# Layer 2 of a graph network: the scatter turned round, the gathered rows multiplied by the identity, and two node phases rearranged

## What was changed

1. Layer 2: `edge_terms` leaves the group's PSUM sum open after the edge and destination terms and adds the gathered rows by a matmul with the identity as the moving operand; there are two such banks, and ScalarE copies the finished sum to `z`. The transposes and VectorE's add go. The scatter takes the form that layers 3 and 4 have: the message is the stationary operand, the result is already feature by node, and two banks alternate; the copy and flips of the window go, and the per-head weight sums come from eight narrow matmuls.
2. Layers 2 to 4: the logits of the lanes and the running maxima stay in PSUM, in part, and one bank holds the transposed weights in place of two.
3. `setup_phase` and `norm0_phase` are one `first_phase`: x is loaded first, the constants are loaded through GpSimd's queue, and the normalisation of x is issued ahead of the index work, its stages skewed over chunks.
4. `norm1_phase` runs its stages skewed over four chunks instead of in pairs of chunks.

```diff
 def edge_terms(g):
     k = g.slot(AHEAD)
-    pe.wait_ge(s.gathered[g.slot(AROUND)], g.uses(AROUND, 16 * TPG))
-    wait_past(pe, s.rows_out, g, 1, 0)
-    settle(pe)
-    for b in range(TPG):
-        last = pe.transpose(rows_bank[:, piece(b)], rows[:, g.slot(AROUND), b, :], sb.ident)
-    last.then_inc(s.rows_T, 1)
-    wait_past(pe, s.z, g, 1, 0)
+    bank = term_bank[g.slot(2)]
+    wait_past(pe, s.z, g, 1, -1)
 ...
-    pe.matmul(term_bank, sb.L2_We, attrs[:, k], start=True, stop=False)
-    pe.matmul(term_bank, dst_rows[side(g), k], onehotT[side(g), pair(g)], start=False, stop=True).then_inc(s.edge_term, 1)
+    settle(pe)
+    pe.matmul(bank, sb.L2_We, attrs[:, k], start=True, stop=False)
+    pe.matmul(bank, dst_rows[side(g), k], onehotT[side(g), pair(g)], start=False, stop=False)
+    pe.wait_ge(s.gathered[g.slot(AROUND)], g.uses(AROUND, 16 * TPG))
+    settle(pe)
+    for b in range(TPG):
+        last = pe.matmul(bank[:, piece(b)], rows[:, g.slot(AROUND), b, :], sb.ident, start=False, stop=b == TPG - 1)
+    last.then_inc(s.edge_term, 1)
 ...
-def scatter(g):      # layer 2 alone
-    ...
-        last = pe.matmul(window_bank, onehot[:, k, b], message[:, g.slot(2), b, :], start=b == 0, stop=b == TPG - 1)
-def flip_window(g):
-    ...
-    pe.transpose(window_T[0][:, 0:W], window[:, 0:D], sb.ident[0:W, 0:W])
-    pe.transpose(window_T[0][0:H, P:P + W], window[:, D:D + H], sb.ident[0:W, 0:W]).then_inc(s.window_T, 1)
-def scatter_T(g):    # layers 3 and 4
+def scatter(g):      # layers 2, 3 and 4
     k, q, j = g.slot(4), g.half(), g.slot(BATCH)
     bank = window_T[g.slot(2)]
 ...
     for b in range(TPG):
         pe.matmul(bank[0:H, P:P + W], weights[:, q, b, j::BATCH], onehot[:, k, b], start=b == 0, stop=b == TPG - 1)
 ...
-        last = pe.matmul(bank[:, 0:W], message[:, g.slot(4), b, :], onehot[:, k, b], start=b == 0, stop=b == TPG - 1)
+        last = pe.matmul(bank[:, 0:W], message[:, g.slot(2 if full else 4), b, :], onehot[:, k, b], start=b == 0, stop=b == TPG - 1)
 ...
 # ScalarE, layer 2: copies of the weight columns and of the window go
-    act.activation(z[:, g.slot(2)], rows_bank, ACT.Copy).then_inc(s.rows_out, 1)
+    act.activation(z[:, g.slot(2)], term_bank[g.slot(2)], ACT.Copy).then_inc(s.z, 1)
 # VectorE, layer 2
-    v.tensor_tensor(z[:, g.slot(2)], term_bank, z[:, g.slot(2)], ALU.add).then_inc(s.z, 1)
 # VectorE, lane scratch; highest and logits are PSUM banks
-    v.tensor_tensor_scan(running, starts[:, 0:GE], lanes, NEG, ALU.add, ALU.max).then_inc(s.running, 1)
+    v.tensor_tensor_scan(highest, starts[:, 0:GE], logits, NEG, ALU.add, ALU.max).then_inc(s.running, 1)
 # norm1_phase (likewise for the other engines)
-    chunks(nc, v, [plus_h, to_x, statistics, lambda c: norm.scale_shift(v, c)])
+    skewed(nc, v, 4, [(2, 0.0, lambda c: norm.scale_shift(v, c)), (1, 0.4, to_x), (1, 1.1, statistics), (0, 3.0, plus_h)])
 # first_phase, VectorE: ahead of the index work
+    skewed(nc, v, 3, [(1, 0.0, lambda c: norm.scale_shift(v, c)), (0, 0.4, statistics), (2, 2.4, rows_out)])
-        setup_phase(nc, io, sb)
-        norm0_phase(nc, io, sb)
+        first_phase(nc, io, sb)
```

More of the change, by code:

```diff
@@ L463, in node_phase, with first_phase, tile @@
     return tile
-def norm0_phase(nc, io, sb):
-    s = sems(nc, "norm0", ln=2, root=2, h=2, transposed=2, kept=2, rows=2, stored=2)
-    with ExitStack() as ctx:
-        tile = node_phase(nc, "norm0", ctx)
+def first_phase(nc, io, sb):
+    s = sems(nc, "setup", "loaded", "prep_loaded", "relative", "starts", "starts_stored", "masked", "folded", "fold_copied",
+             "widest", "widest_T", "narrow", "att", "inside", "cont", "behind",
+             "norm_loaded", "x_first", "x_rest", ln=2, root=2, h=2, transposed=2, kept=2, rows=2, stored=2)
+    x_blocks = io.x.rearrange("(b p) f -> p b f", p=P)
+    loads = [
+        (sb.sources, io.sources), (sb.chunk_ends, io.chunk_ends), (sb.lane_mask, io.lane_mask), (sb.lane_head, io.lane_head),
+        (sb.lane_expand8, io.lane_expand8), (sb.lane_expand4, io.lane_expand4), (sb.ones, io.ones_lanes),
+        (sb.iota, io.iota), (sb.mask4, io.mask4),
+        (sb.expand8, io.expand8), (sb.expand4, io.expand4), (sb.ones_row, io.ones_row),
+        (sb.window_row, io.window),
+        (sb.L0_We, io.L0_We), (sb.L0_W1, io.L0_W1), (sb.L0_W2, io.L0_W2),
+        (sb.L0_b1, io.L0_b1), (sb.L0_b2, io.L0_b2), (sb.L0_gamma, io.L0_gamma), (sb.L0_beta, io.L0_beta),
+        (sb.L0_eps, io.L0_eps.partition_broadcast(P)),
+        (sb.L1_W[:, 0, :], io.L1_WT[0:D]), (sb.L1_W[:, 1, :], io.L1_WT[D:2 * D]),
+        (sb.L1_b, io.L1_b),
+        (sb.L2_Wlr[:, 0:D], io.L2_Wl), (sb.L2_Wlr[:, D:2 * D], io.L2_Wr), (sb.L2_We, io.L2_We),
+        (sb.L2_blr[:, 0:D], io.L2_bl.partition_broadcast(P)), (sb.L2_blr[:, D:2 * D], io.L2_br.partition_broadcast(P)),
+        (sb.L2_att, io.L2_att.partition_broadcast(P)), (sb.L2_batt, io.L2_batt.partition_broadcast(P)),
+        (sb.L2_W1, io.L2_W1), (sb.L2_b1, io.L2_b1),
+        (sb.L2_W2, io.L2_W2.rearrange("(q p) f -> p q f", p=P)), (sb.L2_b2, io.L2_b2),
+        (sb.L2_g1, io.L2_g1.partition_broadcast(P)), (sb.L2_be1, io.L2_be1.partition_broadcast(P)),
+        (sb.L2_g2, io.L2_g2.partition_broadcast(P)), (sb.L2_be2, io.L2_be2.partition_broadcast(P)),
+        (sb.L3_W1x[:, 0:D], io.L3_W1), (sb.L3_W2x[:, 0:D], io.L3_W2),
+        (sb.L3_b1, io.L3_b1.partition_broadcast(P)), (sb.L3_b2, io.L3_b2.partition_broadcast(P)),
+    ]
+    with ExitStack() as ctx:
+        def tile(name, shape, dt=F32):
+            return ctx.enter_context(nc.sbuf_tensor(f"setup_{name}", shape, dt))[:]
+        dst_of = tile("dst_of", [P, T], I32)
+        window_all = tile("window_all", [P, T], I32)
+        here = tile("here", [P, T], I32)
+        before = tile("before", [P, T], I32)
+        starts = tile("starts", [P, T])
+        rel_tile = tile("rel_tile", [P, T])
+        tail = tile("tail", [1, 1])
+        group_dst = tile("group_dst", [PAIRS, 2, GE], I32)
+        group_before = tile("group_before", [PAIRS, 2], I32)
+        cont = tile("cont", [PAIRS, 2, GE])
+        last_dst = tile("last_dst", [8, G], I32)
+        before_dst = tile("before_dst", [8, G], I32)
+        head_mask = tile("head_mask", [P, 8])
+        att = tile("att", [P, 1])
+        w1t = tile("w1t", [P, D])
+        w2t = tile("w2t", [P, D])
+        att1 = tile("att1", [P, 2])
+        att2 = tile("att2", [P, 2])
+        fold1 = tile("fold1", [P, 8])
+        widest = tile("widest", [P, 1])
+        widest_all = tile("widest_all", [1, 1])
+        behind = tile("behind", [1, CHECKS])
+        too_late = tile("too_late", [1, 1])
+        psum = sb.psum
@@ L496, in keep, with _, statistics, rows_out @@
                     act.activation(sb.hT[:, nodes_of(c)], bank[k], ACT.Copy).then_inc(s.kept[k], 1)
-                chunks(nc, act, [lambda c: norm.take_root(act, c), normalise, keep])
+                skewed(nc, act, 3, [(1, 0.0, normalise), (2, 2.0, keep), (0, 2.6, lambda c: norm.take_root(act, c))])
+            @block.vector
+            def _(v):
+                v.memset(tail, NEG).then_inc(s.starts, 1)
+                v.memset(sb.att8, 0.0).then_inc(s.att, 1)
+                def statistics(c):
+                    if c.i is None and c.base == 0:
+                        v.wait_ge(s.x_first, 16)
+                        v.wait_ge(s.norm_loaded, 32)
+                    if c.i is None and c.base == STATIC - 1:
+                        v.wait_ge(s.x_rest, 16)
+                    norm.statistics(v, c, blocks_of(sb, c), s.h)
+                def rows_out(c):
+                    k = c.slot(2)
+                    v.wait_ge(s.h[k], c.nth())
+                    freed(v, s.stored, c, 16)
+                    v.tensor_tensor(rows[:, k], h[:, k], sb.L0_be.unsqueeze(1).broadcast_to([P, TPG, D]), ALU.add).then_inc(s.rows[k], 1)
+                skewed(nc, v, 3, [(1, 0.0, lambda c: norm.scale_shift(v, c)), (0, 0.4, statistics), (2, 2.4, rows_out)])
+                v.wait_ge(s.prep_loaded, 16 * 14)
+                v.tensor_tensor(cont, group_dst, group_before.unsqueeze(2).broadcast_to([PAIRS, 2, GE]), ALU.not_equal).then_inc(s.inside, 1)
+                v.tensor_tensor(sb.inside, last_dst, before_dst, ALU.not_equal).then_inc(s.inside, 1)
+                v.tensor_tensor(rel_tile, dst_of, window_all, ALU.subtract).then_inc(s.relative, 1)
+                v.tensor_tensor(sb.rel_group.rearrange("p (g t) -> p g t", t=TPG), dst_of.rearrange("p (g t) -> p g t", t=TPG),
+                                window_all[:, 0:T:TPG].unsqueeze(2).broadcast_to([P, G, TPG]), ALU.subtract).then_inc(s.relative, 1)
+                v.tensor_tensor(starts, here, before, ALU.not_equal).then_inc(s.relative, 1)
+                v.wait_ge(s.inside, 2)
+                v.tensor_scalar(cont, cont, NEG, None, ALU.mult).then_inc(s.cont, 1)
+                v.tensor_scalar(sb.inside, sb.inside, NEG, None, ALU.mult).then_inc(s.inside, 1)
+                v.wait_ge(s.att, 1)
```

(106 more changed lines are left out.)

208 lines of the change are left out of this document (56 added, 152 removed).

## The computation

```python
h = maximum(layernorm(x), 0)
x = x + L0(h, edge_attr_64)        # relu(h[src] + ea @ We + be), segment sum, MLP, batch norm, relu, + h
h = maximum(layernorm(x), 0)
x = x + L1(h)                      # mean of neighbours, linear, relu
h = maximum(layernorm(x), 0)       # layer 2, 8 heads:
xl, xr = h @ W_l + b_l, h @ W_r + b_r
m = leaky_relu(xl[src] + xr[dst] + edge_attr_128 @ W_e, 0.2)
logits = einsum('eho,ho->eh', m, att)
alpha = exp(logits - segment_max(logits, dst)[dst])   # divided by its segment sum
out = segment_sum(xl[src] * alpha[:, :, None], dst)
# layers 3 and 4 (two GAT convolutions, 4 heads and 1): logits = a_src[src] + a_dst[dst]
```

## Baseline

| | before |
|---|---|
| median of three runs | 7453.26 us (7452.09 to 7484.18) |
| the profiled execution, time / span | 7454.8 / 7453.1 us |
| mean granted TensorE clock | 0.758 |
| busy, share of span: TensorE / weight loads | 64% / 44% |
| busy: VectorE / ScalarE / GpSimd | 36% / 16% / 55% |
| memory traffic | 90 GB/s over the span |

### One profiled run, no edit

The page is one execution under the profiler, slowest core; times in us unless marked ns, Lnnn a source line. Parts: engine busy times, 40 slices in busy tenths (PEclk is TensorE's granted clock), DMA queues, the critical chain, the costliest instruction groups (busy, mean ns, idle before and its releaser), DMA issues. The chain is left out here.

```text
span 7453.1 us, 90352 instructions
## 1 busy us (share of the span) xinstructions
PE 4783.2 (64%) x21959; PEld 3276.2 (44%) x21959; DVE 2694.4 (36%) x8261; ACT 1209.8 (16%) x3182; POOL 4073.4 (55%) x4164
## 2 busy tenths in 40 slices
PE   1576766635555565888888874676666636666666
PEld 1465666524444453333333332454444424444444
DVE  2122222310111112555555564344444424444444
ACT  1011111211111111222222254011111100010101
POOL 3666666156656653666666503565555446655553
PEclk9999999999555555899899887556666656566666
DMA  3233333133333332444444412343333323333332
GB/s 103 80 89 84 89 89 85 51 108 94 91 88 89 93 90 67 124 126 129 125 126 128 124 28 48 82 90 86 85 85 85 81 59 83 87 82 83 82 81 64
DMA packets 561926, 663.96 MB, mean 89 GB/s; under 512 B 197148, under 2 KB 392732, under 8 KB 560781
## 3 DMA queue, kind: packets, MB, share of 16 engines
q1 hardware_dynamic: 428493, 385.34, 17.8%
q0 software_dynamic: 133120, 275.45, 16.8%
HBM read 580.95 MB, written 86.19 MB: 90 GB/s over the span
## 5 line engine op out<-in xcount | busy, mean ns | idle before, releaser
L1781 POOL DMA_INDIRECT soft_rows<-table,sources x2496 | 2495.1, 1000 | 2094.8 <-issue 1171.1
L1412 POOL DMA_INDIRECT sum_rows<-table,sources x832 | 785.5, 944 | 653.5 <-issue 401.8
L1078 POOL DMA_INDIRECT term_rows<-table,sources x832 | 792.6, 953 | 550.0 <-issue 339.2
L1912 PE MATMUL psum<-soft_onehot,soft_message 128*128 128x64 f32 x3328 | 701.8, 380 | 517.1 <-DVE soft_message L2054 475.8
L1912 PEld LDWEIGHTS psum<-soft_onehot,soft_message 128*128 128x128 f32 x3328 | 637.7, 286 | 604.5 <-issue 597.3
L1109 PE MATMUL psum<-term_onehot,term_term 128*128 128x64 f32 x1664 | 406.7, 426 | 444.6 <-DVE sums L1161 349.0
L1109 PEld LDWEIGHTS psum<-term_onehot,term_term 128*128 128x128 f32 x1664 | 370.2, 327 | 493.4 <-issue 493.2
L1155 DVE TENSOR_TENSOR term_term<-psum,term_rows 128x512 f32<-128x512 f32 x208 | 143.3, 689 | 1010.9 <-remote 756.0
L1454 PE MATMUL psum<-sum_onehot,sum_rows 128*128 128x64 f32 x1664 | 351.0, 385 | 235.1 <-DVE weight_sums L1495 109.0
L2005 DVE TENSOR_TENSOR sums<-sums,psum 128x64 f32 x624 | 136.8, 219 | 1007.7 <-DMA adst<-ffn_rows 340.7
L1454 PEld LDWEIGHTS psum<-sum_onehot,sum_rows 128*128 128x128 f32 x1664 | 346.9, 305 | 261.9 <-issue 255.3
(11 more groups left out here) (241 smaller groups left out, 6797.2 us busy)
## 6 DMA issues: line engine op xcount, KB each, us to landing
soft_onehotT<-onehotsT SPq DMA_DIRECT2D x312, 256.0 KB
soft_onehot<-onehots SPq DMA_DIRECT2D x624, 128.0 KB
soft_attrs<-in_ea128T SPq DMA_DIRECT2D x208, 256.0 KB
soft_rows<-table,sources POOLq DMA_INDIRECT x2496
term_attrs<-in_ea64T SPq DMA_DIRECT2D x208, 128.0 KB
onehots<-term_onehot SPq DMA_DIRECT2D x208, 128.0 KB
sum_onehot<-onehots SPq DMA_DIRECT2D x208, 128.0 KB
onehotsT<-sum_flat SPq DMA_DIRECT2D x208, 128.0 KB
```

The costliest lines, as they stand in the source:

```text
L1078: pool.indirect_dma_start(rows[:, k, t, :], None, io.table0[0:NCH * CN], bass.IndirectOffsetOnAxis(sb.sources[:, g * TPG + t:g * TPG + t + ...
L1412: pool.indirect_dma_start(rows[:, k, t, :], None, io.table1[0:NCH * CN], bass.IndirectOffsetOnAxis(sb.sources[:, g * TPG + t:g * TPG + t + ...
L1781: pool.indirect_dma_start(rows[:, k, t, :], None, table[0:NCH * CN], bass.IndirectOffsetOnAxis(sb.sources[:, g * TPG + t:g * TPG + t + 1], ...
L1912: last = pe.matmul(bank[:, 0:W], message[:, g.slot(4), b, :], onehot[:, k, b], start=b == 0, stop=b == TPG - 1)
```

## Forecast, written ahead of the run

The prediction took TensorE with its waits to bound layer 2's sweep, the largest place of the change. It summed 7453 - 50 (layer 2) - 25 (first phase) - 25 (normalisation before layer 1) = 7353 us, and predicted 7355 us, range 7240 to 7440.

## On the chip

Slower: a run takes 0.87% more time than it did.

| | before | after |
|---|---|---|
| median, ten runs each | 7462.2 us (7444.98 to 7493.28) | 7531.37 us (7508.62 to 7540.25) |
| ratio, 95% interval | | 1.0087 (1.007 to 1.0105) |
| the profiled execution, time / span | 7454.8 / 7453.1 us | 7528.7 / 7526.0 us |
| busy: TensorE / weight loads / VectorE | 64 / 44 / 36% | 66 / 46 / 34% |
| mean granted TensorE clock | 0.758 | 0.756 |

What follows compares the result with a forecast made beforehand.

Steps and rivals of the forecast that it cites:

- 100 us gain: Whole kernel: 7453 less 50, 25 and 25 gives 7353 us; faster by over 0.5% was given 0.78.
- TensorE with its waits bounds layer 2: Layer 2 attention sweep: 6.71 us a group, TensorE busy 5.62 us of it at mean clock 0.91.
- about 0.5 us more work a group: Layer 2, TensorE: loses 0.74, 1.20, 0.51 us (transposes, scatter, flips); gains 1.10, 0.61, 1.2 (turned scatter, weight matmuls, identity passes).
- the waits go: Layer 2: 0.61 us a group ahead of flips and part of 0.43 ahead of scatter vanish; net about -0.25 us a group.
- The lane scratch of layers 3 and 4 in PSUM is worth nothing: Layers 3 and 4: lane scratch moves to PSUM at equal instruction counts, put at nothing.
- The merged first phase and the skewed phase before layer 1 save 25 us each: Ahead of layer 1: overlapping two serial phases saves about 25 us; skewing the 95 us normalisation's stages about 25 us.
- The strongest way to a slower kernel: Layer 2: window waits move to the message, added passes run slow (turned scatter 1.94 us, not 1.10): about 7670 us.
- +34 for -50: Layer 2 scatter and gather: forecast net about -0.25 us a group, times 208 groups, -50 us.

## Looking back

### Why the prediction of a 100 us gain was wrong

The kernel became slower by 0.9% (7531.37 against 7462.2 us) where 1.3% faster was forecast. **The main cause is the gathered rows multiplied by the identity in layer 2: with the four transposes and VectorE's add put back, the changed kernel took 7431.04 us on a chip where before takes 7472.35 us, a ratio of 0.9938 for 1.0087, so this part alone costs 111 us.** The eight identity passes hold TensorE for 1.09 us of each group where the transposes held it for 0.49. The second cause is the lane scratch and the single bank of transposed weights in PSUM, 62 us, of which most lies in layer 2, where the forecast had no term for it. Each part of the forecast in turn:

- *TensorE with its waits bounds layer 2.* Right. It is idle for 0.70 us of a group of 7.35 us after the change, and what the identity passes add to it, 0.55 us a group, is paid in full.
- *It gets about 0.5 us more work a group.* This term was mis-sized, and it is the step that failed first. The sum itself gives 0.46 us from its terms. It was summed from busy times, which count the overlap of one run of matmuls with the next. From start to start the transposes held the engine 0.49 us, not 0.74, and the two flips 0.26 us, not 0.51, while the new passes, put at 1.10, 0.61 and 1.2 us, hold it 1.04, 0.55 and 1.09; together they hold it 2.68 us where the old forms held it 1.82. The steady step grew by 0.86 us, and TensorE's busy time by 1.03 us a group (5.62 to 6.65).
- *In exchange the waits go: 0.61 us ahead of the flips and part of the 0.43 us ahead of the scatter.* Right in kind for the scatter, wrong for the gather. With equal work, which the sum had for the scatter (1.71 us on both sides), 0.61 us x 208 would be 127 us. The turned scatter is worth 67 to 77 us, measured twice (with the old one put back alone the kernel took 7610.52 us, ratio 1.0177), though it is 0.26 us more work a group. The identity passes bought no idle time in sum: it was 0.71 us a group without them and 0.70 us with them. The wait ahead of the scatter, of which a part was to go with VectorE's add of 0.67 us, was 0.32 us a group with the add and 0.33 without it. Beside the turned scatter the add did hold TensorE up, for 0.26 us ahead of the next edge term; that wait went, and 0.22 us came back as a wait for ScalarE's exponentials. Net idle time gave 0.39 us a group against 1.03 us of busy time: 0.64 us x 208 = 133 us, and layer 2 took 127.8 us longer, the lane scratch included.
- *The lane scratch of layers 3 and 4 in PSUM is worth nothing, as the instruction counts stay.* Nearly right where it was said, wrong where it was left out: the move in layer 2 has no term in the sum. With scatter and gather both as before, the lane scratch in PSUM (the logits of the lanes and their running maxima) and the single bank of transposed weights cost 62 us (7503.81 against 7442.07 us on one chip, ratios 1.0047 and 0.9961). In their traces 49.5 us of it lie in layer 2 and 9.6 us in layers 3 and 4. With the running maxima of layer 2 in SBUF again and scanned from there, the kernel was 3 us above the one with the whole sweep as before; with two places for the transposed weights, and the maxima in PSUM, it was 26 us above. So either edit alone takes away more than half, the maxima the larger part, and the two shares add up to more than the whole. The kernel with the maxima in SBUF still has the two lane banks and their waits, so these alone are not the cost. How it comes about is open: the scans take 1.21 us in either place, and the difference appears as idle TensorE (1.28 for 1.12 us a group) and a clock of 0.86 for 0.88. Equal counts and equal durations did not mean equal cost.
- *The merged first phase and the skewed phase before layer 1 save 25 us each.* Right in size where they stand: 32.6 and 27.3 us in the trace. Of these 60 us the whole kernel kept 29 to 40 (ratios 0.9961 and 0.9947 for these phases alone, on two chips). Layer 2 with the same instructions took 1458.6 and 1462.2 us with the new and the old phases, so it did not eat the rest; where that goes is not settled. The terms were of the right size for the phases and 10 to 21 us too large for the kernel.
- *The strongest way to a slower kernel: the waits move to the message and the passes run at the slow pace, 7670 us.* Neither happened. The wait for the message was 0.33 us a group after and 0.43 before (0.34 in a second trace of the kernel before), and the mean clock was 0.90 for 0.91. Layer 2 became slower at the quick pace.

Set beside the forecast: the phases gave -29 us for -50, the lane scratch and weights bank +62 for nothing, and the scatter and gather of layer 2 together +34 for -50. The last is identity passes +101 with turned scatter -67, or -77 with +111, as one or the other comes first. The sum is +67 us, for +69 measured. This is less of a proof than it looks, as the +34 is itself the changed kernel's ratio less that of the kernel with the old scatter and the old gather (1.0087 and 1.0041); what it does show is that the ratios of different chips fit together.

Of the transposes, the Trainium skill ("TensorE: Matmul & The Clock Gate", Terms) lists a transpose mode on trn2 as four times faster for FP32. The trace agrees in direction and not in size: 512 columns took 0.49 us as transposes and 1.09 us as products with the identity, 2.2 times as long, and here the measured 2.2 counts.

### What to carry to other kernels

In this kernel an f32 transpose was the cheap way through TensorE: folding it into an open sum as a product with the identity saved an add on VectorE and made 0.49 us of TensorE 1.09. Before doing so, ask whether TensorE waits for that add, and what it would wait for next once the add is gone. Price TensorE's work from start to start in a stretch without waits, since the busy times of groups that follow each other overlap (the four transposes, 0.74 us busy, held the engine 0.49). Removing a round trip (copy out, flip) paid here although it cost 0.26 us more work a group, and removing a single operation of a side engine did not. A move of scratch between memories needs a term of its own, even at equal instruction counts; and when several edits come as one change, time each, as here two losses ate up two gains.

### What the hardware showed that was not expected

Some results of TensorE reach the other engines long after the end that the profile gives. This is one such stretch of the kernel before, TensorE alone (start, duration):

```profile
3627.13 0.66 PE L1856 MATMUL psum<-ident,soft_rows 128*128 128x128 f32 x4
3627.62 1.02 PE L1862 MATMUL psum<-soft_attrs,L_We 128*128 128x512 f32 x2
3628.58 1.12 PE L1863 MATMUL psum<-soft_onehotT,soft_dst_rows 64*128 64x512 f32 x2
3629.68 1.11 PE L1897 MATMUL psum<-soft_message,soft_onehot 128*64 128x136 f32 x8
3630.73 1.04 PE L1870 MATMUL psum<-soft_z,att 128*32 128x512 f32 x2
3636.82 0.34 PE L1919 MATMUL psum<-ident,soft_window 64*128 64x64 f32 x1 [5.05 <-ACT soft_window L1823]
```

and ScalarE at the same time:

```profile
3633.49 0.60 ACT L1818 ACTIVATE soft_z<-psum 128x512 f32<-128x512 f32 x1 [6.17 <-DMA sum_onehot<-onehots]
3636.40 0.28 ACT L1823 ACTIVATE soft_window<-psum 64x136 f32<-64x136 f32 x1 [2.32 <-remote]
```

The transposes end at 3627.79 us and the copy of them starts at 3633.49; the scatter ends at 3630.79 and its window is copied at 3636.40, for which TensorE then idles 5.05 us. Ends of matmuls are modelled in this profile, so either the work really ran later than drawn or its signal came late; the traces do not tell which, and no run was made for it.

A second thing is GpSimd's gather of layer 2: 1043 ns on the mean where VectorE scans with the running maxima in SBUF and 949 ns where they are in PSUM, and the kernel with the shorter gathers was the slower by 62 us.
